# A decoder layer in fp32: context keys and values in three fp32r passes, their weights loaded in the stage before, and the first state tiles of cross-attention loaded into the accumulator

### Which function is being tuned?

```
def cross(query, kv):                      # query (4,512,1024), kv (4,64,1024)
    q = (query @ Wq + bq).reshape(B, L, NKV=8, G=4, 128)       # Wq 1024 x 4096
    k_, v_ = split(kv @ Wkv + bkv, 2, axis=-1)                 # Wkv 1024 x 2048
    scores = einsum('blkgd,bmkd->bkglm', q, k) * scale
    return einsum('bkglm,bmkd->blkgd', softmax(scores), v) @ Wo + bo
x = layernorm(x + self_attention(x))
x = layernorm(x + cross(x, ctx))
x = layernorm(x + ffn(x))
```

### Which lines change?

The weights and the context are loaded in stage 3, into the parts of the attended heads and of the output weights that it has read. In stage 4 ScalarE rounds them to fp32r, VectorE forms the remainders, and TensorE makes three passes of 256 columns for each of the 8 blocks. The bias matmuls move ahead of the last four heads. The first rows of the state are loaded during stage 4 into acc, cross-attention's accumulator, and turned from there; x1_bo then follows into the same place, each pair of tiles once it is turned. The first query weights are loaded in stage 4 too.

```diff
@@ -42,6 +42,8 @@
 HALVES = 2
 HB = B // HALVES
 HT = NT // HALVES
+NCH = 8
+CW = 2 * XKV * XD // NCH
 
...
-def project_out(nc, c, attended, w_raw, x, bo, x1, x1_bo):
+def project_out(nc, c, attended, w_raw, x, bo, x1, x1_bo, ctxT, ctx_raw, wkv, wkv_raw):
...
         bo_loaded, biased, bo_stored = sem("bo_loaded"), two("biased"), two("bo_stored", 16)
                 sp.wait_ge(bo_stored[s], 32 * b + 16 * (tt // 2) + 16)
                 sp.dma_start(x_in[:, s], x[bass.ds(b * L + tt * P, P), :]).then_inc(x_loaded[s], 16)
 
+            def load_wkv(of):
+                for raw, i in of:
+                    sp.dma_start(raw, wkv[:, i * CW:(i + 1) * CW].rearrange("(k p) n -> p k n", p=P)).then_inc(wkv_loaded, 16)
+
             load(0, 0)
             load(0, 1)
             sp.wait_ge(w_split, KD)
             sp.dma_start(bo_b, bo.partition_broadcast(P)).then_inc(bo_loaded, 16)
             load(0, 2)
             load(0, 3)
-            with sp.Fori(1, B) as b:
-                for tt in range(TPB):
-                    load(b, tt)
+            chunks = list(zip(wkv_raw, range(NCH)))
+            sp.dma_start(ctx_raw, ctxT.rearrange("(k p) n -> p k n", p=P)).then_inc(wkv_loaded, 16)
+            load_wkv(chunks[NCH - 2:])
+            for b in range(1, B):
+                load(b, 0)
+                load(b, 1)
+                sp.wait_ge(o_split[1], 2 * b)
+                load_wkv(chunks[2 * b - 2:2 * b])
+                load(b, 2)
+                load(b, 3)
+            sp.wait_ge(wkv_loaded, 16 * (NCH + 1))
 
...
-def project_context(nc, c, ctxT, wkv, bkvT, bqT, kvT, qbias):
-
-
-    CH, WS = 2, 4
-    NCH = 2 * XKV // CH
+def project_context(nc, c, ctx_raw, wkv_raw, k_twice, bkvT, bqT, kvT, qbias, x1, acc, x_first, wqT, wq_raw, wq_loaded):
+
+
+    CH, WS, K2 = 2, 3, 2
+    PIECES = KD // K2
     NB = B * XL
     with ExitStack() as ctx:
         sb = lambda n, s, d=F32: ctx.enter_context(nc.sbuf_tensor(n, s, d))
         sem = lambda n: c.semaphore("p4_" + n)
-        w = sb("wkv", [P, WS, KD, CH * XD])
-        ct = sb("ctxT", [P, KD, NB])
+        w = [sb(f"wkv{n}", [P, WS, KD, CW], F32R) for n in ("h", "l")]
+        ct = [sb(f"ctxT{n}", [P, KD, NB], F32R) for n in ("h", "l")]
         bias = sb("bkvT", [P, 2 * XKV])
         bq = sb("bqT", [P, XH])
-        k_twice = sb("k_twice", [P, XKV * B, 2, XL])
         ps = ctx.enter_context(nc.psum_tensor("kv_ps", [P, 2, BANK], F32))
         qb_ps = ctx.enter_context(nc.psum_tensor("qb_ps", [P, B, XH], F32))
-        w_loaded, c_loaded, b_loaded = [sem(f"w_loaded{s}") for s in range(WS)], sem("c_loaded"), sem("b_loaded")
+        b_loaded, ct_hi, ct_split, w_hi, w_split = (sem(n) for n in ("b_loaded", "ct_hi", "ct_split", "w_hi", "w_split"))
         summed, copied, doubled, qb_summed, qb_copied = sem("summed"), sem("copied"), sem("doubled"), sem("qb_summed"), sem("qb_copied")
         block = ctx.enter_context(nc.Block())
 
+        parts = lambda p: slice(p * K2, (p + 1) * K2)
+        split_count = lambda i: PIECES + i
+        slot = lambda half, i: w[half][:, i % WS]
+
         @block.sync
         def _(sp):
-            wkv_v = wkv.rearrange("(k p) n -> p k n", p=P)
-            sp.dma_start(ct[:], ctxT.rearrange("(k p) n -> p k n", p=P)).then_inc(c_loaded, 16)
-            for i in range(NCH):
-                if i >= WS:
-                    sp.wait_ge(summed, CH * (i - WS + 1))
-                sp.dma_start(w[:, i % WS], wkv_v[:, :, i * CH * XD:(i + 1) * CH * XD]).then_inc(w_loaded[i % WS], 16)
-                if i == 0:
-                    sp.dma_start(bias[:], bkvT).then_inc(b_loaded, 16)
-                    sp.dma_start(bq[:], bqT).then_inc(b_loaded, 16)
+            sp.dma_start(bias[:], bkvT).then_inc(b_loaded, 16)
+            sp.dma_start(bq[:], bqT).then_inc(b_loaded, 16)
+            sp.dma_start(wq_raw[:], wqT[0:2 * XD, :].rearrange("(h p) n -> p h n", p=P)).then_inc(wq_loaded, 16)
+            sp.wait_ge(w_split, split_count(NCH // 2 - 1))
+            for j in range(HT // 2):
+                sp.dma_start(acc[:, 2 * j:2 * j + 2], x1[2 * j * P:(2 * j + 2) * P, :].rearrange("(t p) n -> p t n", p=P)).then_inc(x_first[j], 16)
 
         @block.tensor
         def _(pe):
-            pe.wait_ge(c_loaded, 16)
-            for h in range(2 * XKV):
-                pe.wait_ge(w_loaded[h // CH % WS], 16 * (h // CH // WS + 1))
+            def project(h):
+                i = h // CH
+                if i:
+                    pe.wait_ge(w_split, split_count(i))
                 if h >= 2:
                     pe.wait_ge(copied, h - 1)
                 for k in range(KD):
-                    last = nc.tensor.matmul(ps[:, h % 2, 0:NB], w[:, h // CH % WS, k, h % CH * XD:(h % CH + 1) * XD], ct[:, k, :],
-                                            start=k == 0, stop=k == KD - 1)
+                    if h == 0 and k % K2 == 0:
+                        pe.wait_ge(ct_split, k // K2 + 1)
+                        pe.wait_ge(w_split, k // K2 + 1)
+                    for n, (hw, hc) in enumerate(SPLIT3):
+                        last = nc.tensor.matmul(ps[:, h % 2, 0:NB], w[hw][:, i % WS, k, h % CH * XD:(h % CH + 1) * XD], ct[hc][:, k, :],
+                                                start=(k == 0 and n == 0), stop=(k == KD - 1 and n == 2))
                 last.then_inc(summed, 1)
+
+            for h in range(XKV + XKV // 2):
+                project(h)
             pe.wait_ge(doubled, 2)
             pe.wait_ge(b_loaded, 32)
             for b in range(B):
@@ -838,17 +861,42 @@
                                             k_twice[:, h * B + b].rearrange("p r m -> p (r m)"),
                                             bq[:, h * XG:(h + 1) * XG], start=True, stop=True)
             last.then_inc(qb_summed, 1)
+            for h in range(XKV + XKV // 2, 2 * XKV):
+                project(h)
 
         @block.scalar
         def _(act):
+            def split_w(i):
+                if i >= WS:
+                    act.wait_ge(summed, CH * (i - WS + 1))
+                nc.scalar.copy(slot(0, i), wkv_raw[i]).then_inc(w_hi, 1)
+
+            for p in range(PIECES):
+                nc.scalar.copy(ct[0][:, parts(p)], ctx_raw[:, parts(p)]).then_inc(ct_hi, 1)
+                nc.scalar.copy(slot(0, 0)[:, parts(p)], wkv_raw[0][:, parts(p)]).then_inc(w_hi, 1)
+            split_w(1)
             act.wait_ge(b_loaded, 32)
             for h in range(2 * XKV):
                 act.wait_ge(summed, h + 1)
                 nc.scalar.activation(kvT[:, h, :], ps[:, h % 2, 0:NB], ACT.Identity, bias=bias[:, h:h + 1]).then_inc(copied, 1)
-            act.wait_ge(qb_summed, 1)
-            for hh in range(2):
-                rows = slice(hh * XL, (hh + 1) * XL)
-                nc.scalar.mul(qbias[rows], qb_ps[rows, :, hh:XH:2], XA_SCALE).then_inc(qb_copied, 1)
+                if h % CH == 0 and h // CH + 2 < NCH:
+                    split_w(h // CH + 2)
+                if h == 2 * XKV - 3:
+                    act.wait_ge(qb_summed, 1)
+                    for hh in range(2):
+                        rows = slice(hh * XL, (hh + 1) * XL)
+                        nc.scalar.mul(qbias[rows], qb_ps[rows, :, hh:XH:2], XA_SCALE).then_inc(qb_copied, 1)
+
+        @block.vector
+        def _(dve):
+            for p in range(PIECES):
+                dve.wait_ge(ct_hi, p + 1)
+                nc.vector.tensor_tensor(ct[1][:, parts(p)], ctx_raw[:, parts(p)], ct[0][:, parts(p)], ALU.subtract).then_inc(ct_split, 1)
+                dve.wait_ge(w_hi, p + 1)
+                nc.vector.tensor_tensor(slot(1, 0)[:, parts(p)], wkv_raw[0][:, parts(p)], slot(0, 0)[:, parts(p)], ALU.subtract).then_inc(w_split, 1)
+            for i in range(1, NCH):
+                dve.wait_ge(w_hi, split_count(i))
+                nc.vector.tensor_tensor(slot(1, i), wkv_raw[i], slot(0, i), ALU.subtract).then_inc(w_split, 1)
 
         @block.gpsimd
         def _(pool):
...
-def cross_attend(nc, c, x1, x1_bo, wqT, wo, kvT, qbias, x2, xT, wq_raw, w6, w6_raw, wf, w6_ready):
+def cross_attend(nc, c, x1, x1_bo, wqT, wo, kvT, qbias, x2, acc, x_first, xT, wq_raw, wq_loaded, w6, w6_raw, wf, w6_ready):
...
         x_st = sb("x1_st", [P, 2, D])
         with ExitStack() as before_split:
...
@@ -938,22 +985,27 @@
                     sp.dma_start(x2[at:at + 2 * P, :].rearrange("(t p) n -> p t n", p=P), acc[:, 2 * j:2 * j + 2]).then_inc(stored[j], 16)
 
             for hf in range(HALVES):
-                load_wq(XPAIRS * hf, 0)
-                for t in range(HT):
-                    for i in range(2):
-                        if HT * hf + t >= 2:
-                            sp.wait_ge(x_turned[i], HT * hf + t - 1)
-                    at = hf * HL + t * P
-                    sp.dma_start(x_st[:, t % 2], x1[at:at + P, :]).then_inc(x_staged[t % 2], 16)
-                    if t == 1:
-                        load_wo(XPAIRS * hf, 0)
                 if hf:
-                    load_wq(XPAIRS * hf + 1, 1)
```

(46 more changed lines are left out.)

### What does the profiler show before the change?

The page is one execution under the profiler, slowest core; times in us unless marked ns, Lnnn a source line. Parts: engine busy times, 40 slices in busy tenths (PEclk is TensorE's granted clock), DMA queues, the critical chain, the costliest instruction groups (busy, mean ns, idle before and its releaser), DMA issues. The chain is left out here.

```text
span 2426.8 us, 39421 instructions
## 1 busy us (share of the span) xinstructions
PE 2273.7 (94%) x12370; PEld 1917.6 (79%) x12370; DVE 1642.6 (68%) x2929; ACT 1082.4 (45%) x2422; POOL 984.3 (41%) x1093
## 2 busy tenths in 40 slices
PE   8999799999999799688999999988999999949997
PEld 7888677777777688577888888877888888739997
DVE  4765488888888644206777777796777777734554
ACT  3221399999999400015344344443433443422332
POOL 3563277777777766102222222214222222241110
PEclk9999899999999899889999999999999999979999
DMA  5443344444444233534211212235111212231111
GB/s 180 152 137 98 108 120 134 99 103 99 99 99 101 78 147 147 175 112 166 69 69 69 69 69 69 86 105 191 69 69 69 69 69 69 89 129 52 69 69 52
DMA packets 135191, 244.24 MB, mean 101 GB/s; under 512 B 50304, under 2 KB 59520, under 8 KB 135136
## 3 DMA queue, kind: packets, MB, share of 16 engines
q1 hardware_dynamic: 128224, 218.36, 28.9%
q10 hardware_dynamic: 6912, 25.17, 2.6%
HBM read 170.07 MB, written 56.62 MB: 93 GB/s over the span
## 5 line engine op out<-in xcount | busy, mean ns | idle before, releaser
L1203 DVE TENSOR_TENSOR acc<-o_ps,acc 128x512 f32<-128x512 f32 x512 | 342.4, 687 | 111.3 <-PE o_ps L1035 94.6
L629 POOL TENSOR_TENSOR probs<-probs,share 128x128 f32<-128x128 f32 (+3 forms) x520 | 358.0, 720 | 126.5 <-DVE share L598 126.5
L1299 POOL TENSOR_TENSOR xp<-xp,xshare 128x512 f32<-128x512 f32 x64 | 66.8, 1044 | 638.9 <-DVE xshare L1192 638.9
L1102 ACT CAST uh<-gu_ps 64x512 fp32r<-64x512 f32 x256 | 148.9, 582 | 308.9 <-PE gu_ps L995 305.7
L548 ACT ACTIVATE probs<-sc,low 128x128 f32<-128x128 f32 (+3 forms) x524 | 276.6, 545 | 0.0
L602 DVE TENSOR_TENSOR pTl<-tp,pTh 128x512 fp32r<-128x512 f32 (+1 forms) x258 | 212.8, 825 | 63.8 <-ACT pTh L553 49.8
L1178 DVE TENSOR_TENSOR ul<-gu_ps,uh 64x512 fp32r<-64x512 f32 x256 | 176.2, 688 | 79.1 <-ACT uh L1102 77.3
L1035 PE MATMUL o_ps<-uh,xpTh 128*128 128x512 f32 x512 | 208.4, 407 | 12.8 <-DVE acc L1203 12.8
L1005 PE MATMUL s_ps<-x1Th,gh 128*128 128x512 f32 x512 | 208.1, 406 | 1.5 <-DVE x1Tl L1209 1.5
L1288 POOL TENSOR_TENSOR xwol<-xwo_raw,xwoh 128x512 fp32r<-128x512 f32 x128 | 161.6, 1294 | 117.4 <-ACT xwoh L1096 117.4
L1005 PE MATMUL s_ps<-x1Th,gl 128*128 128x512 f32 x512 | 202.4, 395 | 0.0
(11 more groups left out here) (193 smaller groups left out, 5380.0 us busy)
## 6 DMA issues: line engine op xcount, KB each, us to landing
wq_raw<-in_wqT_dram SPq DMA_DIRECT2D x32, 1024.0 KB, 4.8
xwo_raw<-in_xa_wo_dram SPq DMA_DIRECT2D x32, 1024.0 KB, 4.9
qT<-qs SPq DMA_DIRECT2D x396, 64.0 KB, 1.8
x_raw<-in_xT_dram SPq DMA_DIRECT2D x32, 256.0 KB, 3.6
qs<-qk_hi SPq DMA_DIRECT2D x32, 256.0 KB, 2.0
qs<-qk_lo SPq DMA_DIRECT2D x32, 256.0 KB, 2.0
rest<-both SPq DMA_DIRECT2D x64, 128.0 KB, 2.2
attended<-both SPq DMA_DIRECT2D x64, 128.0 KB, 2.3
```

The costliest lines, as they stand in the source:

```text
L629: nc.gpsimd.tensor_tensor(s, s, share[:, j, q:q + 1].to_broadcast([P, PW[q]]), ALU.mult).then_inc(shared, 1)
L1203: nc.vector.tensor_tensor(a, o_ps[j][:], a, ALU.add).then_inc(added[j], 1)
```

### How fast was the old version?

| what | us |
|---|---|
| median of 3 runs (lowest, highest) | 2430.47 (2429.93, 2431.4) |
| the profiled execution's own time | 2428.48 |
| its span in the trace | 2426.8 |
| TensorE busy, whole span | 2273.7 (94%) |
| 1000 to 1010: TensorE busy, granted clock, DMA | 0.00, 0.50, 197 GB/s |
| 1010 to 1020 | 7.01, 0.57, 347 GB/s |
| 1030 to 1040 | 10.00, 1.00, 161 GB/s |
| 1070 to 1080 | 9.69, 0.83, 2 GB/s |
| 1080 to 1090 | 2.27, 0.50, 314 GB/s |
| 1090 to 1100 | 7.63, 0.81, 215 GB/s |
| transposes that wait for tiles of x1, 1087 us on: the first, all five waits | 7.4, 10.7 |
| the last state tile of stage 3: load issued, its sum begun after the last matmul | 982.15, about 993.6 |

### What happened to the run time?

The edit saved 0.87% of the run time.

| | before | after |
|---|---|---|
| median us (lowest, highest) | 2430.34 (2429.93, 2431.4), 4 runs | 2409.21 (2408.97, 2410.32), 4 runs |
| the profiled execution's own time | 2428.48 | 2410.32 |
| its span in the trace | 2426.8 | 2408.6 |
| TensorE busy in the span | 2273.7 | 2270.6 |
| 1000 to 1010: TensorE busy, granted clock | 0.00, 0.50 | 1.97, 0.50 |

The change made the kernel 21.1 us faster; the ratio is 0.9913, 95% interval 0.9896 to 0.993. The two profiled executions differ by only 18.2 us: the one of before lay 1.9 us under its median, the one of after 1.1 us above. In the trace of after the last sum of the output projection begins at 995.15 us, against 993.58 before. The stretch that the change touches, from the first load issued by stage 4 to the first score of cross-attention, can be compared by itself: it became 20.44 us shorter.

What follows compares the result with a forecast made beforehand. TensorE was taken to bound the stretch, idle only at its two ends. Gains of 8.6 + 7.9 - 2.5 + 6.4 + 3.5 = 23.9 us gave 2406.5 us, in a range of 2401 to 2413.

Steps and rivals of the forecast that it cites:

- stage opens, to head 0 summed: Front of stage 4: load gone, first operands split in four pieces, head 0 done 7.3 us after opening, 7.9 us less.
- the other 15 heads: Context heads in stage 4: 2.9 us each, 8.6 us less in all; low clock adds 2.5 us for the last four.
- the row of bias matmuls: The 64 bias instructions in stage 4: still 8.6 us, as before.
- to the first transpose of cross-attention: Opening of cross-attention: state and query weights already in place, so 7.4 us shrink to about 1 us, 6.4 us less.
- to the first score: Eight tiles of transposes in cross-attention, 20.7 us before: waits for single tiles and low clock at first, 3.5 us less.
- The loads in the output projection: New loads lie beside a full TensorE in the output projection, whose state tiles have slack; no cost in the sum.
- the strongest way to no gain: Output projection: 9 MB of loads share a queue, state tiles hold four batches 6 us each; 2431 us or above; within 0.2%: 0.03.

### Why was the prediction right, and which term was too small?

The forecast was 2406.5 us with a range of 2401 to 2413; the measured median is 2409.21 us, 21.1 us below the kernel before where 23.9 us had been summed. The main cause is the idle time of TensorE at both ends of the context stage, which it had spent waiting for loads: the shorter front, the shorter wait for the state and the faster transposes made 17.2 of the 20.4 us that the touched stretch lost in the traces. The shorter matmuls gave the rest, less what the clock took. Step by step, in us, the first two columns by the traces:

| step | before | after | change | forecast |
|---|---|---|---|---|
| stage opens, to head 0 summed | 15.27 | 7.67 | -7.6 | -7.9 |
| the other 15 heads | 51.53 | 46.15 | -5.4 | -8.6 + 2.5 |
| the row of bias matmuls | 8.60 | 10.78 | +2.2 | 0 |
| to the first transpose of cross-attention | 7.37 | 0.93 | -6.4 | -6.4 |
| to the first score | 20.72 | 17.52 | -3.2 | -3.5 |
| sum | 103.49 | 83.05 | -20.4 | -23.9 |

- The front: that the loads would leave it, and that head 0, split in four pieces and at half the clock, would be summed 7.3 us after the opening, held (7.67 us). TensorE waited 2.1 us for the first piece and for none behind it; the rest of head 0 went at the pace of the half clock. With the loads put back at the start of the stage, and all else as in the changed kernel, head 0 came at 15.74 us and the kernel took 2414.6 us, 5.4 us more.
- The loads in the output projection: the forecast held them harmless, and the strongest way to no gain was that they would hold its tiles. They do not. From the same matmul to the last sum the projection took 171.77 us with them and 171.76 us without; its first matmuls, ahead of the loads, are left out of both, as the clock rose in them at different moments.
- The heads: three passes of 256 columns each, at 0.12 us, make 2.88 us where one fp32 product made 3.45 us; heads 1 to 11 ran at 2.89 us. With one fp32 product in their place and the early loads kept, the kernel took 2414.4 us, 5.2 us more.
- The end of the stage: the wait of 7.4 us for the state fell to 0.9 us, and the transposes came 3.2 us faster. With these loads alone put back, the kernel took 2417.9 us, 8.7 us more.
- The step that was mis-sized is the clock. The forecast held the row of bias matmuls at the 8.6 us of before and said of the low clock: "I add 2.5 us for the four heads behind them". The heads lost 2.8 us, but the row itself lost 2.2 us as well, since the granted clock fell 3.0 us into it, and 5.6 us into it in the trace of before: together 5.0 us. In a second profile of the changed kernel the row took 9.07 us and the heads lost 2.9 us, 3.4 us in all, so how far the term was off depends on the execution. The 8.6 us were not free of the clock either: at 2.4 GHz the 64 instructions take 0.11 us each, 7.0 us in all. Spread one by one behind the blocks of the last four heads, the same matmuls left the clock at 1.00 to the end of the stage, and the kernel took 2401.7 us, 7.5 us less than the changed one. In the traces the four heads and their bias took 6.7 us less, all of it by the clock.

With one part undone at a time (the three passes, the early weights, the early state) the kernel took 5.2, 5.4 and 8.7 us more than the 2409.2 us of the changed one, 19.3 us in all. In the traces the touched stretch grew by 5.0, 6.1 and 9.8 us, 20.8 us in all, against the 20.4 us that it had lost. So the gain is close to the sum of its parts. It is not known more closely than to a few us: on another occasion the changed kernel took 2407.5 us, 23.1 us below the kernel before, and its touched stretch was 23.3 us shorter than before, near the 23.9 us forecast.

### What carries over to other kernels?

At a barrier between stages, look at what the first instruction behind it waits for. If it is a load of something known before the barrier, and the stage ahead has both idle queues and buffers that it has finished reading, the whole wait is to be had, and the check on it is whether the stage ahead takes as long as before, to the tenth of a microsecond. A run of many small matmuls should not stand in one piece: here it took the clock from itself and from what followed. One small matmul behind each large block made the kernel 7.5 us faster for the same work; the small ones were issued no faster there, but the clock stayed up.

### What did the runs show of the hardware?

- TensorE was busy without a break when its clock fell. In a row of 64 instructions of four columns, each behind a weight load, the granted clock went to 0.50, and the next matmuls of 256 columns ran at 0.21 us each for 5.7 us before they ran at 0.12 us. That fall came in each of seven profiles with such a row. The same 64 instructions among matmuls of 256 columns left it at 1.00, and so did the fp32 products of 256 columns in the kernel before, with a weight load each as well (1.00 from 1020 to 1070 us).
- An instruction of the row takes 0.11 us at 2.4 GHz, in the row and behind a block of three passes alike, and 0.21 us at 1.2 GHz.
- When the clock rises and falls differs between executions of one kernel. Head 0 of the changed kernel was summed 7.67 us after the stage opened in one profile and 6.85 us in another, and its bias row took 10.78 and 9.07 us. The Trainium skill, "TensorE: Matmul & The Clock Gate", Part 1, "What's actually happening", says that the throttled state is the default, that activity lifts it, and that the moment varies from run to run. The rise in the two profiles agrees with that: TensorE began at 1008.03 us in both, and the granted clock of 1010 to 1020 was 0.79 in one and 0.92 in the other.
- An fp32r matmul of 256 columns with a weight load of its own follows the one before it by 0.12 us at 2.4 GHz and 0.213 us at 1.2 GHz (24 of them in 5.12 us, from 1008.60 to 1013.72). The same page of the Trainium skill, Part 2, "Back-to-back issue gap", has N / 1.2 ns for the gap of a cold matmul by itself and N / 2.4 + 2.5 ns for that of a warm one. By that formula 256 columns are an estimate of 213 ns cold, which the trace matches, and of 109 ns warm, where the trace has 120 ns; the measurement decides.
- One fp32 product of 128 by 256 is two instructions and took 0.43 us (3.45 us for eight); three passes in fp32r took 0.36 us.
